# Query products on GpSimd and an earlier place for two matrix spreads, in a two-layer kernel

**Profile.** One profiled execution on the slowest core, in us unless ns is written; L12 is line 12 of the kernel. 1 busy time (PEld: TensorE's weight loads), 2 busy tenths in 40 slices (PEclk: granted clock), 3 DMA queues, 4 the chain that ended last, 5 costly groups with the idle time before them and its releaser, 6 DMA issues. The chain is left out here.

```text
span 842.2 us, 11373 instructions
## 1 busy us (share of the span) xinstructions
PE 760.2 (90%) x3947; PEld 556.4 (66%) x3956; DVE 536.6 (64%) x1307; ACT 265.0 (31%) x414; POOL 214.6 (25%) x188
## 2 busy tenths in 40 slices
PE   5898999989999999999999498997866999999964
PEld 4422332467788888887456387686644999999954
DVE  4597997268545545556799999997775343343426
ACT  2454767544334434343580211122220000000000
POOL 4470000032223223230030001965002343444310
PEclk9988999989999999999999799999978999999985
DMA  8594000110111111140123007000018899999824
GB/s 288 147 213 91 2 3 3 38 38 20 51 43 56 37 56 39 55 151 1 38 81 105 3 1 205 21 1 1 2 50 301 278 354 337 351 337 348 298 78 146
DMA packets 38035, 98.27 MB, mean 117 GB/s; under 512 B 5262, under 2 KB 18246, under 8 KB 37030
## 3 DMA queue, kind: packets, MB, share of 16 engines
q1 hardware_dynamic: 33894, 87.91, 32.5%
q0 software_dynamic: 3648, 9.38, 2.9%
q10 hardware_dynamic: 448, 0.39, 0.2%
HBM read 84.17 MB, written 13.69 MB: 116 GB/s over the span
## 5 line engine op out<-in xcount | busy, mean ns | idle before, releaser
L1317 PE MATMUL psum<-xr,wr 128*128 128x512 f32 x600 | 146.3, 394 | 1.0 <-DVE arena L1941 1.0
L1317 PEld LDWEIGHTS psum<-xr,wr 128*128 128x128 f32 x600 | 114.2, 191 | 25.6 <-issue 1.7
L707 POOL TENSOR_TENSOR wr<-ring,wr 128x512 fp32r<-128x512 f32 (+1 forms) x50 | 55.1, 1123 | 260.6 <-ACT wr L873 260.6
L1791 DVE TENSOR_REDUCE small<-psum 128x1 f32<-128x512 f32 x128 | 81.0, 684 | 13.2 <-PE psum L1196 12.5
L1630 PEld LDWEIGHTS psum<-arena 128*128 128x128 f32 x700 | 83.5, 192 | 3.3 <-issue 1.5
L1630 PE MATMUL psum<-arena 128*128 128x128 f32 x700 | 83.9, 275 | 1.1 <-ACT arena L1084 1.1
L1640 PE MATMUL psum<-arena 128*128 128x256 f32 x350 | 83.1, 385 | 1.9 <-DVE arena L2408 1.9
L2397 DVE TENSOR_SCALAR arena<-psum,arena 128x256 f32<-128x256 f32 x35 | 16.9, 484 | 102.7 <-PE psum L1640 102.7
L1328 PE MATMUL psum<-hr,wr 128*128 128x512 f32 x300 | 76.6, 391 | 0.9 <-DVE hr L1878 0.9
L852 ACT ACTIVATE arena<-psum 128x1024 f32<-128x1024 f32 x64 | 63.2, 1023 | 31.2 <-PE psum L1206 30.4
L1904 DVE TENSOR_TENSOR hid<-hid,psum 128x512 f32<-128x512 f32 x50 | 34.4, 687 | 60.2 <-ACT hid L879 60.0
(11 more groups left out here) (372 smaller groups left out, 1168.8 us busy)
## 6 DMA issues: line engine op xcount, KB each, us to landing
arena<-in_w1u SPq DMA_DIRECT2D x35, 642.5 KB, 6.0
arena<-in_w1d SPq DMA_DIRECT2D x35, 640.0 KB, 5.5
ring<-in_w SPq DMA_DIRECT2D x25, 384.0 KB, 3.0
part_scratch<-arena SPq DMA_DIRECT2D x12, 256.0 KB, 4.1
arena<-z_scratch SPq DMA_DIRECT2D x8, 384.0 KB, 6.5
arena<-part_scratch SPq DMA_DIRECT2D x9, 256.0 KB, 7.7
qkv_scratch<-arena SPq DMA_DIRECT2D x4, 512.0 KB, 2.8
arena<-qkv_scratch SPq DMA_DIRECT2D x4, 512.0 KB, 4.0
```

Of the source, the lines that this page charges most:

```text
L707: pool.tensor_tensor(wr0[:, k, LO, part], ring0[:, k, part], wr0[:, k, HI, part], ALU.subtract).then_inc(s["w0_lo"], 1)
L1317: ins = pe.matmul(bank[2 * b + m][:, :], wr0[:, k, w, lo:lo + P], xr[:, x, f, half(b)], start=(f == 0 and (w, x) == PARTS[0]), stop=(f == ...
L1791: dve.tensor_reduce(nm[:, g % 2, at16:at16 + 1], full("scores", n), AX, ALU.max, negate=True).then_inc(s["bank_free"], 1)
```

**Starting point.**

| what | value |
|---|---|
| median of 3 runs | 844.11 us (843.14 to 847.79) |
| profiled execution, its own time | 844.6 us |
| span of the profiled execution | 842.2 us |
| busy TensorE / VectorE / ScalarE / GpSimd | 760.2 / 536.6 / 265.0 / 214.6 us |
| solve, products and scan of the delta rule | about 453 to 575 us of the span |

**Reference program.**

```python
def step(S, inp):
    q_t, k_t, v_t, g_t, b_t = inp
    S = S * jnp.exp(g_t)[..., None, None]
    mem = jnp.einsum('bhk,bhkv->bhv', k_t, S)
    delta = (v_t - mem) * b_t[..., None]
    S = S + jnp.einsum('bhk,bhv->bhkv', k_t, delta)
    o_t = jnp.einsum('bhk,bhkv->bhv', q_t, S)
    return (S, o_t)
```

**Patch.** The eight query products (line 2188) leave VectorE's stream between the trees of M and are formed by GpSimd, as soon as the solve's rows are complete (`blocks` at 2). They and the decays are counted by a semaphore of their own, and the counts on `x_prod` shrink by C. On TensorE, the first two spreads of M come between the sixth and the seventh query sum instead of behind the eighth.

```diff
@@ GpSimd
-            ins.then_inc(s["decays"], 1)
-
-            pool.wait_ge(s["x_prod"], 2 * C + O_OWN)
+            ins.then_inc(s["pool_prod"], 1)
+
+            pool.wait_ge(s["blocks"], 2)
+            for t in range(C):
+                pool.tensor_tensor(q_prod(t), Xt[:, 0:t + 1, DV:XR, :],
+                                   Ru[:, t, 0:t + 1, :].unsqueeze(2).broadcast_to((P, t + 1, DK, CC)),
+                                   ALU.mult).then_inc(s["pool_prod"], 1)
+            pool.wait_ge(s["x_prod"], DK + O_OWN)
             pool.wait_ge(s["scan_lo"], 1)
             for t in range(O_OWN, C):
                 if t == C - 1:
                     pool.wait_ge(s["n_sum"], DK + 3)
                 o_product(pool, t).then_inc(s["x_prod"], 1)
-            pool.wait_ge(s["x_prod"], 3 * C)
+            pool.wait_ge(s["x_prod"], DK + C)
@@ TensorE
             def o_sum(t):
-                pe.wait_ge(s["x_prod"], 2 * C + t + 1)
+                pe.wait_ge(s["x_prod"], DK + t + 1)
...
-            for t in range(C):
-                pe.wait_ge(s["x_prod"], DK + t + 1)
+            def query_sum(t):
+                pe.wait_ge(s["pool_prod"], t + 2)
                 to = bank[t // 4][:, t % 4 * CT:(t % 4 + 1) * CT]
...
+            for t in range(C - 2):
+                query_sum(t)
             spread_m(0)
             spread_m(1)
+            for t in range(C - 2, C):
+                query_sum(t)
             pe.wait_ge(s["qp_in"], 2)
@@ VectorE
-            dve.wait_ge(s["decays"], 1)
+            dve.wait_ge(s["pool_prod"], 1)
...
-            for t in range(C):
-                dve.tensor_tensor(q_prod(t), Xt[:, 0:t + 1, DV:XR, :],
-                                  Ru[:, t, 0:t + 1, :].unsqueeze(2).broadcast_to((P, t + 1, DK, CC)),
-                                  ALU.mult).then_inc(s["x_prod"], 1)
```

**Predicted.** VectorE was taken to set the pace up to the scan: 5.3 us less, some 0.15 back, and the new order's delay start the scan 4.1 us earlier; less 0.3 for a late matrix, net 3.8 us: 840.3 us, range 838.6 to 843.0.

**Effect.** The edit cost 0.91% of the run time.

The changed kernel took 853.53 us (median of 4, 850.25 to 854.38) against 844.22 us before: a ratio of 1.0091, 95% interval 1.0061 to 1.0121. It is slower by about 0.9%. In a second set of runs the ratio was 1.0096 (1.0063 to 1.0128). The profiled execution took 850.25 us, its span is 847.9 us.

The account below looks back on a forecast made before the run.

Parts of the forecast that it names:

- VectorE's diagonal add comes 5.2 us earlier without the products: On VectorE ahead of the scan: without the eight query products the add ends 5.3 us earlier, some 0.15 us given back.
- The move itself costs nothing: GpSimd, idle since its decays, forms the eight products in 10 to 11 us, done before TensorE's query sums at 504.
- The rate: GpSimd's speed, 2048 elements in 4536 ns, from which 10 to 11 us was forecast for the 4,608 elements.
- the strongest way to the other side: GpSimd's 11 us stretches VectorE's products beside it: 7 to 8 us more, near 848 us; slower by over 0.5% given 0.08.
- the stretch by two thirds: Assumed lengthening of VectorE's first products beside GpSimd's 11 us, giving 7 to 8 us more before the last offset products.
- The new order costs 1.1 us at the scan's first reduction and 0.3 us later: Late query sums delay ScalarE's copies: first reduction at 519.6, not 518.5; a later matrix may come some 0.3 us late.
- All behind the scan shifts along: Everything after the scan follows from its start, so the net 3.8 us reaches the end.

**Why the prediction was wrong.**

The change made the kernel slower (853.5 us against 844.2, ratio 1.0091) where 840.3 us was predicted. The main cause is that GpSimd's query products and VectorE's products, each with two inputs in SBUF (the memory that holds `arena`), held each other up: VectorE, rid of eight products, reached the diagonal add, behind which M may be spread, 2.1 us later than before and not 5.2 us earlier. The second cause is the new order on TensorE, two spreads of M ahead of the last two query sums, which cost 4.1 us where 1.4 was forecast. Together they make the scan end 6.1 us later, counted from the end of the triangular solve, where 3.8 us earlier was forecast: of these 9.9 us some 7.2 are the hold-up and 2.7 the order. The 6.1 us lie inside the interval of the whole difference (5.2 to 10.2 us by the ratio), and the rest of it was not traced.

- **VectorE's diagonal add comes 5.2 us earlier without the products: the removal was right, the sum was wrong.** With GpSimd writing zeros in place of its products, all else as changed, the add started 39.3 us after the solve, 5.5 us earlier than before. With the products it started at 46.8 us, 2.1 us later than before: 7.5 us were lost to the hold-up.
- **The move itself costs nothing, as GpSimd has idled and needs 10 to 11 us: this step failed.** The eight products took 24.57 us, and VectorE's operations beside them were stretched: six products of 2048 elements by 0.68 us each (4.1), two of the tree's sums by 3.8 together, two products of 1024 by 1.1, in all 9.0 us. The add came only 2.1 us later because the removed products gave 5.4 us back and VectorE waited 1.4 us less for TensorE's sums (0.6 us for 2.0). The 9.0 us are near the 10 us that GpSimd's own work takes at the rate it has beside the scan (an estimate from 4536 ns for 2048 elements; the eight products have 4,608). The operations alternate. GpSimd's last product and VectorE's operations beside it, start and us:

```profile
489.31 4.17 DVE L2157 TENSOR_TENSOR arena<-arena 128x2048 f32<-128x2048 f32 x1
491.29 4.40 POOL L732 TENSOR_TENSOR arena<-arena 128x1024 f32<-128x1024 f32 x1
493.40 2.57 DVE L2166 TENSOR_TENSOR arena<-arena 128x256 f32<-128x256 f32 x1
```

GpSimd's 1024 elements took 4.40 us: 2.2 until VectorE's product was done (at 493.48) and 2.2 of their own. VectorE's sum of 256 elements, begun meanwhile, ended 0.3 us behind GpSimd and took 2.57 us for 0.42. So VectorE, the engine that sets the pace, paid for GpSimd's work almost in full. With GpSimd reading another tensor, nothing changed (24.57 us, ratio 1.0091); with writes and no reads it took 4.22 us and left VectorE's products at their old 2.2 us.

The Trainium skill, "SBUF — State Buffer", section "Who interferes with whom", states that a VectorE instruction with two SBUF inputs contends with a GpSimd instruction that reads SBUF, not with one that only writes it. By the section "Summary: rules for kernel authors" of the same page of the Trainium skill the second one to issue is fully blocked until the first is done. The traces agree: 24.57 us with reads, 4.22 us without, and durations that are the sum of the two.

- **The rate was taken from the wrong neighbour.** GpSimd's 4536 ns stand beside the scan, whose multiplies take M from PSUM: VectorE has one SBUF input there. These multiplies take nearly as long beside that GpSimd product (first row, 527.7 to 532.2) as in a stretch where GpSimd idles (second row, 546.9 to 548.7), by lines and forms in the kernel before (busy us, mean ns):

```profile
L2222 DVE TENSOR_TENSOR arena<-arena,psum 128x128 f32<-128x128 f32 x11 | 2.6, 278 | 0.0
L2222 DVE TENSOR_TENSOR arena<-arena,psum 128x128 f32<-128x128 f32 x5 | 1.2, 275 | 0.0
```

The trace of the kernel before had the right neighbour, too. The small multiplies by which GpSimd forms the decays run beside VectorE's pair products (keys with keys), two SBUF inputs each, and the groups of GpSimd there read:

```profile
L724 POOL TENSOR_TENSOR arena<-arena,rt 128x16 f32<-128x16 f32 x1 | 1.4, 1387 | 37.6 <-ACT rt L984 37.6
...
L724 POOL TENSOR_TENSOR arena<-arena,rt 128x112 f32<-128x112 f32 x1 | 0.8, 752 | 0.1
```

Sixteen elements take 1.39 us and 112 take 0.75: the durations don't follow GpSimd's sizes but the shrinking products of VectorE next to them (1.22 us for 1024 elements down to 0.28 for 128). The prediction looked at VectorE's side alone: 6.16 us for the pair products beside the decays. Eight products of the same sizes without GpSimd take 5.43 us in the same trace, so VectorE lost 0.73 us to at most 448 elements of GpSimd. By elements that is some 7.5 us or more for the 4,608 of the query products (an estimate from these two rows): the figure that was held against the hold-up already gave its price.

The prediction named the hold-up as the strongest way to the other side, at 7 to 8 us and a time near 848 us, and thought it unlikely. That it cost 7.5 us is in part luck: the stretch by two thirds came from no row, and the two engines held each other up for 24.57 us, not 11. The time was 5.5 us above 848; 2.7 us of that are the order, which cost more, too.

- **The new order costs 1.1 us at the scan's first reduction and 0.3 us later: right in kind, too small.** The first reduction does wait for the offsets N, which ScalarE copies behind the late copy of the queries Q. With GpSimd's reads gone and the matrices early it waited 0.83 us, but the scan lost 1.8 us more to late matrices, where 0.3 was in the sum; the stretch from the diagonal add to the end of the scan grew by 2.9 us against the old order. With the matrices late, as they came in the changed kernel, TensorE stood idle for 5.66 us with two query sums still undone, its clock fell to half, the first reduction waited 2.5 us and the scan 1.5 us more for late matrices, and that stretch grew by 4.1 us. Undoing the order alone brought the ratio from 1.0096 to 1.0045 (1.0017 to 1.0072); making the order change alone cost 1.0059 (1.0031 to 1.0087). In no combination did the new order pay.
- **All behind the scan shifts along: this held in the main.** Between the scan's last reduction and the end of the routing the kernels before and after differ by no more than 0.5 us (64.1 and 64.5 us).

What stays open: with GpSimd's reads gone and the new order the scan ended 2.8 us earlier, but the median was only 1.0 us lower, which its interval doesn't tell from none. In its trace TensorE's granted clock was 0.66 on the mean of 5 us behind the scan, where that of the kernel before shows 1.00. The clock alone doesn't explain it: with the reads gone and the old order it was 0.66 there, too, and yet the rest of the span behind the scan's last reductions took 267.9 us, as before (267.8). In the run in question that rest took 269.9 us; over the eight traces, two of them of the changed kernel, it lay between 265.8 and 270.8 us, and what makes it differ was not traced.

**What to carry to other kernels.**

Work given from VectorE to an idle GpSimd isn't free because GpSimd idles. Ask what VectorE does beside it: in the scan here, with at most one SBUF input to an operation, VectorE paid next to nothing (278 ns for 275); beside products of two SBUF inputs it paid for nearly all of GpSimd's own time (9.0 us of some 10). Before such a move, look in the trace for small GpSimd operations whose durations follow VectorE's sizes rather than their own, and compare VectorE's operations of one size with and without GpSimd beside them. And on an engine that takes its work in order, don't put work that waits for a late result ahead of work that is ready: if the result slips, the ready work, and all that hangs on it, slips too.

**What the runs showed of the hardware that wasn't expected.**

In the changed kernel TensorE's granted clock fell while the engine waited for the matrices, and the spreads then ran at 1.2 GHz. The stretches of waiting and of spreading, first before, then after (us, busy of PE, PEld, DVE, ACT, POOL, granted clock, DMA share, GB/s):

```profile
514.20:517.40 3.20, 0.00 (x0) 0.00 (x0) 3.10 (x7) 1.33 (x3) 0.00 (x0) 1.00 0.89 255
517.45:519.30 1.85, 1.85 (x5) 0.89 (x6) 1.85 (x4) 0.38 (x2) 0.00 (x0) 1.00 0.15 38
```

```profile
512.57:518.20 5.63, 0.00 (x1) 0.00 (x0) 5.49 (x11) 0.00 (x0) 0.00 (x0) 0.70 0.90 184
518.24:521.00 2.76, 2.76 (x4) 1.21 (x5) 2.76 (x4) 0.00 (x0) 0.00 (x0) 0.50 0.02 4
```

After a wait of 3.3 us the clock was still full (2.4 GHz) and one of these matmuls took 592 ns; after 5.66 us it stood at 0.50 and one took 1061 ns. The mean of 0.70 over the second wait puts the fall some 2.3 us into it (an estimate: full for 0.4 of 5.63 us), sooner than the 3.3 us that the kernel before waited at the full clock; so the length of the wait alone did not decide it. With the order change alone TensorE waited 7.08 us and the four spreads took 3.78 us. The fall costs the chain 1.7 us here (3.67 us for 1.98), a part of the 4.1 us of the order; the first reduction's wait for the offsets is longer by as much (2.52 us, and 0.83 with the matrices early). The Trainium skill, "TensorE: Matmul & The Clock Gate", section "What's actually happening", gives two levels, 1.2 and 2.4 GHz; the trace agrees with 0.50 and 1.00.
